# Attention heads in pairs on the two partition halves, with the rope scores shared, in an adaLN block

### What does this kernel compute?

```python
mod = (silu(c) @ wmod).reshape(8, 6, 1, 256)          # sa, ca, ga, sb, cb, gb; |ga|, |gb| at least 0.25
h = layernorm(x) * (1 + ca) + sa
kv_latent = h @ w_kv_down
k = concat([(kv_latent @ w_kv_up_k) by head, rope(h @ w_k_rope) for every head])
v = (kv_latent @ w_kv_up_v) by head
q = concat([(h @ w_q_down @ w_q_up) by head, rope(h @ w_q_rope) for every head])
attn = softmax(einsum("bqhd,bkhd->bhqk", q, k) / sqrt(32))
x = x + ga * (einsum("bhqk,bkhd->bqhd", attn, v) @ w_out)
h = layernorm(x) * (1 + cb) + sb
hidden = fwht(silu(h @ W1.T) * (h @ W3.T))            # Walsh-Hadamard transform over 1024
x = x + gb * (hidden @ W2.T)
```

### Which lines change?

Heads go in pairs: each group's four heads are two on partitions 0 to 63 and two on 64 to 127, with 48 content rows each (and the row of maxima at 63). The rope parts are no longer copied to every head; each sequence has one operand with them on both halves. A score tile becomes two accumulating matmuls, content (64 rows) and rope (48 rows). A maxima tile holds the content scores only; the rope scores, the same for all heads, are computed once per block of queries, copied to SBUF by ScalarE, and added by VectorE in the instruction that takes the maximum, which also writes its sums back to PSUM. The order of the tiles in a step alternates the halves. The maxima of a group are transposed in one piece, not four. W2 is loaded at the start, mixed on TensorE before the first scores, and its butterflies and its split move to GpSimd in the first four sequences. The stack tiles are cleared at the start.

```diff
-    CONTENT_AT = 3 * HD
-    MROW = CONTENT_AT + 3 * HD
+    HALF = P // 2
+    MROW = HALF - 1
+    PAIRS = J // 2
+    ORDER = (1, 3, 0, 2)
     SCALE = float(1.0 / (2 * HD) ** 0.5)
     EPS = 1e-5
+    LOWEST = -3.4028234e38
     TILES = J * STEPS
     STACK_DMAS = 6
-    STAGED = 16 * 6
+    STAGED = 16 * 12
...
-        rope_rows = sb("rope_rows", [3 * HD, 2, S], f32r)[:, :, :]
+        rope = [sb(f"rope{i}", [P, 2, S], f32r) for i in range(2)]
+        rope_scores = sb("rope_scores", [P, TT, S])
         v_new = sb("v_new", [P, TT, D])
-        maxima = [sb(f"maxima{i}", [P, TT, J]) for i in range(2)]
-        neg_max = sb("neg_max", [J, S], f32r)
+        maxima = [sb(f"maxima{i}", [P, J * TT]) for i in range(2)]
+        neg_max = sb("neg_max", [J * TT, P], f32r)
...
-            (4, "q0", "nxt"), (5, "k0", "nxt"), (6, "maxT2", "cur"), (7, "v0", "nxt"), (7, "fw0", "ffn"),
-            (8, "q1", "nxt"), (8, "fw1", "ffn"), (9, "k1", "nxt"), (9, "fw2", "ffn"), (10, "maxT3", "cur"),
-            (11, "out0", "prev"), (12, "out1", "prev"), (13, "v1", "nxt"), (13, "fw3", "ffn"),
+            (4, "q0", "nxt"), (5, "k0", "nxt"), (6, "maxT2", "cur"), (7, "v0", "nxt"),
+            (8, "q1", "nxt"), (9, "k1", "nxt"), (10, "maxT3", "cur"),
+            (11, "out0", "prev"), (12, "out1", "prev"), (13, "v1", "nxt"),
...
+        def sc_place(n, s, j):
+
+            return (TILES * n + J * s + j) % 3
+
+        def max_use(n, u, at):
+
+            return (TILES + TT) * n + J * u + at + min(u, TT - 1) + 1
+
+        def rope_use(n, qt):
+
+            return (TILES + TT) * n + (J + 1) * qt
+
+        def max_place(use):
+
+            return MAXB + use % 3
+
+        def max_place_free(use):
+
+            n, at = divmod(use - 3, TILES + TT)
+            if use < 3:
+                return []
+            if at < (J + 1) * TT and at % (J + 1) == 0:
+                return [(rope_read, TT * n + at // (J + 1) + 1)]
+            return [(max_free, TILES * n + at - min(at // (J + 1), TT - 1))]
...
-            return (stack[g][CONTENT_AT + part:CONTENT_AT + 3 * HD:3, :, side, :],
+            return (stack[g][part:P:4, side, :, :],
                     parts[J * HD * (g % 2):J * HD * (g % 2 + 1), g // 2, which, :])
 
-        max_row = lambda g: stack[g][MROW:MROW + 1, :, 0, :]
+        def rope_part(n, part, side, half):
+
+            at = HALF * half + HD * part
+            return (rope[n % 2][at:at + HD, side, :], ROPE_PARTS[part][side][HD * side:HD * (side + 1), :])
+
+        rows_of = lambda j, count: slice(HALF * (j % 2), HALF * (j % 2) + count)
+        max_row = lambda g: stack[g][MROW:P:HALF, 0, :, :]
+        ROPE_SCORES_AT = tuple(range(STEPS - LEAD - 1, STEPS - LEAD + TT - 1))
+
+        W2_BANKS = ((SCB + 2, lo_done, 3), (PVB, lo_done, 4), (SCB + 1, mod_sb, 4), (SCB, v_evac, 2))
...
+            sp.wait_ge(w_lo_done, 1)
+            sp.dma_start(hada[:, :], hada_in).then_inc(hada_sb, 16)
+            sp.dma_start(w2_raw[:, :, :], w2t.rearrange("(t p) d -> p t d", p=P)).then_inc(w_loaded[2], 16)
...
-                wait(sp, rope_copied[NG - 1], n)
-                for part, sources in enumerate(ROPE_PARTS):
+                wait(sp, sc_full, TILES * (n - 1))
+                for part in range(3):
                     for a in sides:
-                        move(rope_rows[HD * part:HD * (part + 1), a, :], sources[a][a * HD:(a + 1) * HD, :], rope_staged)
+                        for half in range(2):
+                            move(*rope_part(n, part, a, half), rope_staged)
...
-                    for t in range(TT):
-                        last = nc.tensor.transpose(ps[0:J, bank, t * P:(t + 1) * P], maxima[n % 2][:, t, :], ident)
-                elif name[:2] == "fw":
-                    pe.wait_ge(hada_sb, 16)
-                    pe.wait_ge(w_loaded[2], 16)
-                    last = nc.tensor.matmul(ps[:, bank, :], hada[:, :], w2_raw[:, :, :].rearrange("p t d -> p (t d)")[:, n * S:(n + 1) * S],
-                                            start=True, stop=True)
+                    last = nc.tensor.transpose(ps[0:J * TT, bank, 0:P], maxima[n % 2][:, :], ident)
...
+            def mix_w2(i):
+
+                bank, semaphore, count = W2_BANKS[i]
+                pe.wait_ge(semaphore, count)
+                pe.wait_ge(hada_sb, 16)
+                pe.wait_ge(w_loaded[2], 16)
+                nc.tensor.matmul(ps[:, bank, :], hada[:, :], w2_raw[:, :, :].rearrange("p t d -> p (t d)")[:, i * S:(i + 1) * S],
+                                 start=True, stop=True).then_inc(fw_full, 1)
...
+                    if k.kinds == FIRST and s >= STEPS - FW:
+                        mix_w2(s - (STEPS - FW))
+
                     def max_tile(j):
                         n, mg, qt = ahead
-                        if qt == 0 and j == 0:
+                        at = ORDER.index(j)
+                        if qt == 0 and at == 0:
                             wait(pe, stack_loaded[mg], LOADED * (n + 1))
-                            wait(pe, rope_copied[mg], n + 1)
-                        if k.kinds == FIRST and (mg, qt, j) == (0, 0, J // 2):
-                            pe.wait_ge(rope_half, 1)
-                        at = J * (TT * mg + qt) + j
-                        tile = TILES * n + at
-                        wait(pe, max_free, tile + (1 - max_ago[at]))
-                        nc.tensor.matmul(ps[:, MAXB + max_turn[at], :], stack[mg][0:MROW, j, 0, qt * P:(qt + 1) * P],
-                                         stack[mg][0:MROW, j, 1, :], start=True, stop=True).then_inc(max_full, 1)
-
-                    def score_tile(j):
+                        use = max_use(n, TT * mg + qt, at)
+                        for semaphore, count in max_place_free(use):
+                            wait(pe, semaphore, count)
+                        rows = rows_of(j, MROW)
+                        nc.tensor.matmul(ps[:, max_place(use), :], stack[mg][rows, 0, j // 2, qt * P:(qt + 1) * P],
+                                         stack[mg][rows, 1, j // 2, :], start=True, stop=True).then_inc(max_full, 1)
+
+                    def rope_tile(n, qt):
+                        if qt == 0:
+                            wait(pe, rope_staged, STAGED * (n + 1))
+                        use = rope_use(n, qt)
+                        for semaphore, count in max_place_free(use):
+                            wait(pe, semaphore, count)
+                        rows = rows_of(0, 3 * HD)
+                        nc.tensor.matmul(ps[:, max_place(use), :], rope[n % 2][rows, 0, qt * P:(qt + 1) * P],
+                                         rope[n % 2][rows, 1, :], start=True, stop=True).then_inc(rope_full, 1)
+
+                    def content_score(j):
                         if kt == 0 and j == 0:
                             wait(pe, max_loaded, 16 * (NG * k.b + g + 1))
-                        at = J * s + j
-                        wait(pe, exp_done, TILES * k.b + (at + 1 - sc_ago[at]))
-                        nc.tensor.matmul(ps[:, SCB + sc_turn[at], :], stack[g][0:MROW + 1, j, 1, kt * P:(kt + 1) * P],
-                                         stack[g][0:MROW + 1, j, 0, :], start=True, stop=True).then_inc(sc_full, 1)
-
-
-                    for j, tile in ((0, max_tile), (0, score_tile), (1, max_tile), (1, score_tile), (2, max_tile),
-                                    (2, score_tile), (3, max_tile), (3, score_tile)):
-                        if (j, tile) == (2, score_tile):
-                            for name in k.at(s):
-                                task(k, name)
-                            if s > 0 and k.cur:
-                                prob_v(k.b, s - 1)
-                            if s == 0 and k.prev:
-                                prob_v(k.b - 1, STEPS - 1)
-                        if ahead if tile is max_tile else k.cur:
-                            tile(j)
+                        wait(pe, exp_done, TILES * k.b + J * s + j - 2)
+                        rows = rows_of(j, HALF)
+                        nc.tensor.matmul(ps[:, SCB + sc_place(k.b, s, j), :], stack[g][rows, 1, j // 2, kt * P:(kt + 1) * P],
+                                         stack[g][rows, 0, j // 2, :], start=True, stop=False)
+
+                    def rope_score(j):
+                        rows = rows_of(j, 3 * HD)
+                        nc.tensor.matmul(ps[:, SCB + sc_place(k.b, s, j), :], rope[k.b % 2][rows, 1, kt * P:(kt + 1) * P],
+                                         rope[k.b % 2][rows, 0, :], start=False, stop=True).then_inc(sc_full, 1)
+
+                    if k.cur:
+                        content_score(0)
+                    if ahead:
+                        max_tile(1)
+                    if k.cur:
+                        rope_score(0)
+                    if ahead:
+                        max_tile(3)
+                    for name in k.at(s):
+                        task(k, name)
+                    if k.cur:
```

(143 more changed lines are left out.)

41 lines of the change are left out of this document (11 added, 30 removed).

### What did one profiled run look like?

How to read it: one execution, slowest core, us unless ns; L and a number is a source line. 1 busy time by engine, 2 the same in 40 slices (tenths; PEclk the granted TensorE clock), 3 DMA queues, 4 the chain that set the end, 5 groups by cost and what they waited for, 6 DMA issues and landing times.

```text
span 816.9 us, 12521 instructions
## 1 busy us (share of the span) xinstructions
PE 795.7 (97%) x4324; PEld 547.8 (67%) x4324; DVE 515.7 (63%) x926; ACT 456.1 (56%) x854; POOL 386.3 (47%) x299
## 2 busy tenths in 40 slices
PE   5899999999999999999999999999999999999997
PEld 4465555655655655655655654479898898988987
DVE  2878878778778778778778776663534334343342
ACT  3256777677677677676677687752424234241331
POOL 4283556556556656556556651554333414234111
PEclk9769999999999999999999999999999999999999
DMA  5422322322322422421422424010110000001010
GB/s 185 130 66 82 95 66 95 106 63 86 106 62 87 106 62 88 106 67 56 106 62 62 106 61 176 22 27 8 33 33 0 32 0 32 30 3 32 0 33 26
DMA packets 44113, 53.00 MB, mean 65 GB/s; under 512 B 13896, under 2 KB 25416, under 8 KB 44064
## 3 DMA queue, kind: packets, MB, share of 16 engines
q1 hardware_dynamic: 43552, 51.75, 21.8%
q10 hardware_dynamic: 512, 0.62, 0.3%
HBM read 16.39 MB, written 4.47 MB: 26 GB/s over the span
## 4 chain that ended last, share of the span: by engine, by line
PE 91%; DVE 4%; POOL 1%; DMA 1%; ACT 1%; SPq 1%; issue 0%; POOLq 0%; ACTq 0%; DVEq 0%
PE ps L500 29%; PE ps L616 17%; PE ps L608 15%; PE ps L526 15%; PE ps L676 11%; PE ps L506 2%; PE ps L561 2%; DVE maxima L957 1%; DMA wmod_sb<-wmod 1%; DVE rope_s L969 1%; DVE trig L968 1%; DVE kv L971 1%; ACT probs L754 1%; DMA stack<-parts 0%; PE ps L565 0%
## 5 line engine op out<-in xcount | busy, mean ns | idle before, releaser
L957 DVE TENSOR_REDUCE maxima<-ps 128x1 f32<-128x512 f32 x512 | 319.6, 681 | 85.6 <-PE ps L608 85.3
L754 ACT ACTIVATE probs<-ps 128x512 f32<-128x512 f32 x512 | 272.0, 608 | 107.6 <-PE ps L616 107.5
L616 PE MATMUL ps<-stack 97*128 97x512 f32 x512 | 216.6, 427 | 1.1 <-ACT probs L754 1.1
L608 PE MATMUL ps<-stack 96*128 96x512 f32 x512 | 209.9, 417 | 3.5 <-DVE maxima L957 1.9
L616 PEld LDWEIGHTS ps<-stack 97*128 97x128 f32 x512 | 97.1, 191 | 129.3 <-ACT probs L754 65.7
L526 PE MATMUL ps<-probs,v_ones 128*32 128x512 f32 x1024 | 136.4, 605 | 0.0
L804 ACT ACTIVATE silu_sb<-ps 128x512 f32<-128x512 f32 x64 | 38.2, 597 | 162.0 <-PE ps L500 161.9
L1084 POOL CAST stack<-rope_rows 48x4096 fp32r<-48x4096 f32 (+1 forms) x32 | 113.1, 3544 | 23.7 <-DMA rope_rows<-r_hi 23.2
L608 PEld LDWEIGHTS ps<-stack 96*128 96x128 f32 x512 | 100.2, 197 | 29.0 <-DVE maxima L957 10.5
L1006 DVE TENSOR_TENSOR hid<-ps,silu_sb 128x512 f32<-128x512 f32 x64 | 44.2, 690 | 97.4 <-PE ps L500 90.3
L1061 POOL TENSOR_TENSOR h_lo<-h_raw,h_hi 128x512 fp32r<-128x512 f32 x32 | 40.9, 1286 | 88.1 <-ACT h_hi L699 87.8
(11 more groups left out here) (114 smaller groups left out, 996.2 us busy)
## 6 DMA issues: line engine op xcount, KB each, us to landing
stack<-parts SPq DMA_DIRECT2D x190, 128.0 KB, 2.8
x<-x_in SPq DMA_DIRECT2D x8, 512.0 KB, 4.2
attn<-pv_sb SPq DMA_DIRECT2D x32, 128.0 KB
inv<-inv_dram SPq DMA_DIRECT2D x16, 256.0 KB
out<-x SPq DMA_DIRECT2D x7, 512.0 KB, 3.1
gate_now<-gates_dram SPq DMA_DIRECT2D x16, 128.0 KB, 3.7
wmod_sb<-wmod SPq DMA_DIRECT2D x1, 1024.0 KB, 10.0
w_raw<-w2t SPq DMA_DIRECT2D x1, 1024.0 KB, 5.8
```

What stands on the lines that cost most here:

```text
L608: nc.tensor.matmul(ps[:, MAXB + max_turn[at], :], stack[mg][0:MROW, j, 0, qt * P:(qt + 1) * P], stack[mg][0:MROW, j, 1, :], start=True, st ...
L616: nc.tensor.matmul(ps[:, SCB + sc_turn[at], :], stack[g][0:MROW + 1, j, 1, kt * P:(kt + 1) * P], stack[g][0:MROW + 1, j, 0, :], start=True ...
L754: nc.scalar.activation(probs[:, s % 2, j, :], ps[:, SCB + sc_turn[J * s + j], :], ACT.Exp, scale=SCALE).then_inc(exp_done, 1)
L957: nc.vector.tensor_reduce(out=maxima[mg % 2][:, qt, j:j + 1], in_=ps[:, MAXB + max_turn[at], :], axis=AX.X, op=ALU.max).then_inc(max_free, 1)
```

### How fast was the old version?

| what | before |
|---|---|
| median time of 3 runs | 817.43 us (816.82 to 818.07) |
| the profiled execution, its span | 818.84 us, 816.9 us |
| PE busy | 795.7 us (97%) |
| DVE busy | 515.7 us (63%) |
| ACT busy | 456.1 us (56%) |
| POOL busy | 386.3 us (47%) |
| L957 DVE maxima reductions | x512, 319.6 us |
| L616, L608 PE score and maxima tiles | x512 each, 216.6 and 209.9 us |
| L526 PE probability products | x1024, 136.4 us |
| L1084 POOL rope copies | x32, 113.1 us |

### What was predicted before the run?

TensorE was taken as the bound, needing about 53 us a sequence with VectorE nearly binding; 55.5 us with waits, 41 us less over eight, about 2 us lost at the start and 1 to 2 regained: 777 us, range 757 to 805.

### What happened to the run time?

Change in run time: +2.9%.

The changed kernel takes 841.93 us (839.27 to 842.98, 4 runs) where the kernel before takes 817.75 us beside it: 1.029 times as long, 95% interval 1.026 to 1.032. The forecast was 777 us, 757 to 805.

What follows compares the result with a forecast made beforehand.

Steps and rivals of the forecast that it cites:

- the 55.5 forecast: Attention stages: one sequence takes 55.5 us, 5.2 us less than 60.7, giving 41 us less over eight.
- The start, put at 2 us: Start of the kernel: the earlier 1 MB load, the clearing and twelve small transfers cost about 2 us.
- That tiles on the two halves overlap: Attention steps on TensorE: neighbouring matmuls of at most 64 rows on opposite partition halves stream together as a pair.
- six slots at 0.235 us each: Attention steps on TensorE: six slots, 1.4 us, instead of eight; 0.47 us less a step, 7.5 us a sequence.
- 2.5 us of waiting: Attention on TensorE: waiting, with three maxima banks and all maxima before the products, between 53 and 55.5 us a sequence.
- the single transposes: Maxima transposes on TensorE: they fall from four to one, about 1.2 us less a sequence.
- projections and transposes, which it put at 14 us: TensorE work outside tiles and probability products: some 14 us a sequence, obtained by the difference.
- the bound that I took it for: VectorE in attention: nearly binds at 48 to 54 us a sequence, allowing up to 0.1 us more between maxima starts.
- The rope tiles: Attention on TensorE: four shared rope tiles cost 1 us a sequence.
- The other side: Attention steps: pairs don't overlap, so twelve slots, 0.94 us more over 128 steps, about 930 us; slower given 0.13.

### Why was the prediction wrong?

What was forecast: 777 us, from 817, since TensorE would need six tile slots a step and not eight, would then wait a little for VectorE, and would lose 2 us at the start. Measured: 841.9 us against 817.75, 1.029 (1.026 to 1.032).

**The main causes.** The loss has two parts. 13.4 of the 24.3 us by which the profiled span grew arise before the second sequence's latent copy, and most of that is W2's mixing: with its four matmuls taken off TensorE that copy came at 66.6 us and not at 76.1 (62.7 before the change), and the kernel took 834.0 us. The other 10.4 us arise in the next six sequences, 62.4 us each and not 60.7: the slots saved were real, but they were lost again to seams (the extra time that TensorE takes where a group of tiles begins or ends) and to waits for the readers of three banks. With ScalarE and VectorE reading only half of each tile a sequence took 59.0 us and the kernel 812.25 us. Against the forecast, which missed by 65 us, the weight is the other way: a sequence took 6.9 us more than the 55.5 forecast, some 55 us over eight, and the start 11 us more.

**The start, put at 2 us, cost 13.4.** The forecast counted the load of W2, the clearing and the small transfers, and gave the four mixing matmuls no price, for at the end of attention they had cost 1.02 us each. Moved to the fill, they met a granted clock of 0.50 (1.2 GHz), where each takes 2.08 us, and TensorE's order put one before each of the last four steps of maxima tiles, which could not go on meanwhile. Four times 2.08 is 8.3 us; their removal moved that copy by 9.5 us and the median time by 7.9, and ended the stretch at half clock at 58.3 us and not at 68.6 (53.7 before the change). TensorE was not always busy there, but the mixing did not fall into its gaps: it stood in the chain to the first score tile. Part of this is chance: in another execution of the same fill (it had the rope tiles left out only later) the clock was back at 62.9 us and the copy came at 72.7, so that the start cost 10 to 13 us and the mixing 6 to 10 of them. The remaining 3.9 us were not taken apart by a run. The first maxima tile starts 1.9 us later (33.8 and not 32.0 us), and the stack's transfers start 1.7 us later behind the doubled rope transfers.

**That tiles on the two halves overlap, which the whole gain hung on, was right.** Pairs start within 0.01 us of each other, and within a group a pair follows a pair after 0.23 us. The Trainium skill, "TensorE: Matmul & The Clock Gate", section "Why this matters for your kernels", says that matmuls in distinct row groups run concurrently, with starts at most 4 ns apart; the trace agrees for most pairs (3 ns apart in the median over six sequences).

**The step that failed in steady state: six slots at 0.235 us each, 7.5 us a sequence less.** The starts of all matmuls of six sequences, put down to the matmul that holds the array until the next start, give, in us a sequence:

| kernel | maxima and score tiles | products | other work | sum |
|---|---|---|---|---|
| before | 32.4 | 15.9 | 12.4 | 60.6 |
| changed | 34.1 | 15.8 | 12.4 | 62.3 |
| changed, readers of half tiles | 30.9 | 15.9 | 12.1 | 58.9 |

The forecast stands for 25.8 in the first column (32.4 less 7.5, and 0.9 for the rope tiles), and allowed 2.5 us of waiting besides (53 to 55.5 us). The difference of 34.1 from 25.8 is 8.3 us:

- Waits for readers, 3.1 us (34.1 less 30.9, which short readers took away), 0.6 more than was allowed. Now two scores and then four maxima come in a burst at three banks each. I had named this wait, but only for the maxima. The scores have it too: the second of a step needs the exponential of the third of the step before. When the projections and transposes, which lie in this gap, were moved away from it, the kernel took 884.8 us, and TensorE waited for ScalarE 82 times in 380 us. Not all of the waits are for banks: the largest sum that the trace names in the changed kernel, 3.9 us in the same 380 us, is the first query projection of the next sequence waiting until VectorE has read the latent (2.7 us with short readers, 7 times and not 6).
- Seams, 5.1 us (30.9 less 25.8). A slot is 0.235 us only among its like. The last tiles before a projection, a transpose or the products hold TensorE 0.32 us, and the first tiles of a group 0.34. Before the change, full-height tiles passed into a full-height projection at 0.235, and a step had one group; now it has two and pays at both ends of both. Counted by place in the run with short readers (what each such interval takes beyond 0.235 us, cut off at 0.345 us to leave waits out), 1.5 us a sequence are at the starts of the added groups and 2.7 us more than before at the ends of groups, 4.2 of the 5.1. The seams also took back what the single transposes saved, as the unchanged 12.4 shows: transposes fell from 2.1 to 1.1 us, but the first matmul of each projection now holds TensorE 0.1 us longer, 0.9 us a sequence. The Trainium skill, "TensorEngine Tiling (Array Packing)", Key Properties, says that a change of the tiling mode drains TensorE; the pairs' 0.32 us before a full-height matmul, where before it was 0.235, agrees, though no run isolates the drain. That a group's first tiles cost 0.34 also holds behind the products of the kernel before, so that part is no matter of halves but of the number of groups.

A projection in TensorE's timeline, of the same kind before and after the change, shows three of these places (tiles into L500 or L517, its first matmul, and the tiles behind it):

```profile
204.41 0.40 PE L616 MATMUL ps<-stack 97*128 97x512 f32 x1
204.65 0.40 PE L608 MATMUL ps<-stack 96*128 96x512 f32 x1
204.88 0.40 PE L500 MATMUL ps<-kv,wb_hi 128*128 128x512 f32 x1
205.11 0.40 PE L500 MATMUL ps<-kv,wb_lo 128*128 128x512 f32 x1
205.44 1.07 PE L526 MATMUL ps<-probs,v_ones 128*32 128x512 f32 x8
```

```profile
221.36 0.39 PE L654 MATMUL ps<-rope 48*128 48x512 f32 x1
...
221.68 0.50 PE L517 MATMUL ps<-kv,wb_hi 128*128 128x512 f32 x1
222.01 0.40 PE L517 MATMUL ps<-kv,wb_lo 128*128 128x512 f32 x1
222.34 0.50 PE L649 MATMUL ps<-stack 64*128 64x512 f32 x1
...
222.68 0.40 PE L654 MATMUL ps<-rope 48*128 48x512 f32 x1
```

The kernel before had seams too: its eight slots a step came to 32.4 us a sequence and not to the 30.1 that 0.235 us each gives. The forecast counted these 2.3 us as projections and transposes, which it put at 14 us and which take 12.4.

That these 5.1 us are mostly the seams' is read from the intervals in the traces, less about 1 us of waits that short readers still left; no run varied the seams alone, so it is not shown by an experiment. The one that was to do it, short readers with the tasks moved next to the products, took 834.4 us, since new waits hid them.

**VectorE was not the bound that I took it for.** I allowed 0.1 us more for each maximum; it was 0.03 (0.65 us between starts and not 0.62), and VectorE was busy 42 us of 50. With the old reduction put back a sequence took 0.8 us less and the kernel 835.5 us.

**The rope tiles** were priced at 1 us a sequence. Without them, after the first sequence, it was 1.1 us less, and the kernel took 833.9 us: right.

**The other side** was put at 930 us, on halves that don't overlap. The time ended slower although they overlap: the start, to which the forecast gave 2 us, and the seams, to which it gave nothing, took more than the six slots saved.

### What carries over to other kernels?

Before work is moved out of a busy tail into a fill, ask at which clock the fill runs and whether the engine's order puts the work on the chain to the first result; four matmuls of 1 us cost 6 to 10 us here. Tiles packed on the two partition halves pay per slot only in long groups: count the groups in a step and price both ends of each from a place where such a passage already stands in the trace (about 0.1 us each here). Packing also turns a stream into bursts, so count the banks against the longest burst and the reader's whole latency, not only its throughput.

### What did the runs show that I had not expected?

- Half-height tiles start in pairs within 0.01 us, but going from them to full-height work costs 0.32 us for the last pair; a full-height tile passed into a full-height projection at 0.235 us, though into the products, whose matmuls have 32 columns of weights, at 0.33 us. The projection's first matmul behind half-height tiles holds TensorE 0.1 us longer too (0.335 us and not 0.233 for one of 512 columns).
- At the lower clock the 512-column fp32 mixing matmul, two passes, took 2.08 us against 1.02 us at the higher one, and the stretch at the lower clock grew from 23.9 to 37.5 us as the first scores came later, so that work which had met the higher clock ran at the lower one.
- The clock's return is not the same in two executions of the same fill: 62.9 and 68.6 us, 5 and 9 us after the first score tile; measured from the first sequence's latent copy, the second's came after 54.4 and 56.3 us.
- The add-and-maximum on VectorE is two instructions in the trace, of 715 and 141 ns on average, yet they follow each other every 0.65 us, only 0.03 us more than the plain reduction.
